# Chunks of 3, 4, 6 and 3 groups in the routing of a two-layer expert and graph kernel, the third chunk's last steps between the first items

**Profiler page.** How to read it: one execution, slowest core, us unless ns; L and a number is a source line. 1 busy time by engine, 2 the same in 40 slices (tenths; PEclk the granted TensorE clock), 3 DMA queues, 4 the chain that set the end, 5 groups by cost and what they waited for, 6 DMA issues and landing times.

```text
span 1394.8 us, 28447 instructions
## 1 busy us (share of the span) xinstructions
PE 1242.7 (89%) x7190; PEld 1010.5 (72%) x7191; DVE 795.4 (57%) x2186; ACT 530.5 (38%) x1084; POOL 566.4 (41%) x712
## 2 busy tenths in 40 slices
PE   7989997896999966999999999995899989898974
PEld 5555553785788855888888888884777777777762
DVE  2688878577634422444444444443577777777762
ACT  4656564441223311222333223331455444454530
POOL 3545776554454476033023202004445454454300
PEclk9999999899999987999999999998999999999996
DMA  9557665554565547344234333113257676676745
GB/s 310 165 165 231 205 193 174 178 157 146 161 192 160 190 162 214 98 146 143 83 116 143 102 98 98 55 54 98 82 162 204 201 215 184 207 212 192 193 116 172
DMA packets 172356, 222.33 MB, mean 159 GB/s; under 512 B 34176, under 2 KB 131200, under 8 KB 172288
## 3 DMA queue, kind: packets, MB, share of 16 engines
q1 hardware_dynamic: 133632, 129.29, 31.4%
q0 software_dynamic: 38656, 92.30, 21.7%
HBM read 159.00 MB, written 62.52 MB: 159 GB/s over the span
## 4 chain that ended last, share of the span: by engine, by line
PE 47%; DVE 7%; issue 3%; DMA 1%; POOL 1%; ACT 1%; SPq 1%; DVEq 0%; POOLq 0%
PE bank L1113 26%; PE bank L1203 8%; PE bank L1189 5%; PE bank L1241 4%; PE bank L1137 3%; DVE work L1750 2%; DVE w_lo L1825 1%; PE bank L1105 1%; PE bank L1215 1%; POOL work L754 1%; DVE st L1765 1%; DVE work L1757 1%; DVE w_lo L1831 1%; ACT xg L944 1%; DMA work<-xs_dram 0%
## 5 line engine op out<-in xcount | busy, mean ns | idle before, releaser
L881 ACT ACTIVATE hsT_hi<-bank 128x512 fp32r<-128x512 f32 x135 | 80.7, 598 | 375.4 <-PE bank L1137 372.4
L1674 DVE TENSOR_TENSOR work<-bank,work 128x512 f32<-128x512 f32 x135 | 93.4, 692 | 179.0 <-PE bank L1113 89.1
L1113 PE MATMUL bank<-w_hi,xsT_hi 128*128 x540 | 182.7, 420 | 0.0
L1203 PE MATMUL bank<-gw_sb,work 128*128 128x256 f32 x768 | 181.3, 386 | 0.0
L1113 PE MATMUL bank<-w_lo,xsT_hi 128*128 x540 | 171.0, 398 | 0.0
L1113 PE MATMUL bank<-w_hi,xsT_lo 128*128 x540 | 168.5, 393 | 0.0
L666 POOL DMA_DIRECT2D w_hi<-in_w x48 | 35.6, 758 | 298.2 <-PE bank L1113 296.3
L1203 PEld LDWEIGHTS bank<-gw_sb,work 128*128 128x128 f32 x768 | 141.7, 191 | 17.8 <-ACT work L939 0.2
L754 POOL DMA_INDIRECT work<-ys_dram,slot_now x128 | 124.2, 970 | 49.4 <-issue 36.0
L642 POOL DMA_INDIRECT xs_dram<-xg,slot_now x128 | 126.3, 987 | 38.2 <-issue 33.1
L1667 DVE TENSOR_TENSOR hsT_lo<-bank,hsT_hi 128x512 fp32r<-128x512 f32 x135 | 93.4, 692 | 76.6 <-ACT hsT_hi L881 75.7
(11 more groups left out here) (187 smaller groups left out, 2239.9 us busy)
## 6 DMA issues: line engine op xcount, KB each, us to landing
work<-in_we SPq DMA_DIRECT2D x128, 256.0 KB, 3.0
work<-in_w POOLq DMA_DIRECT2D x48, 512.0 KB, 4.4
w_hi<-in_w POOLq DMA_DIRECT2D x48, 512.0 KB, 5.6
work<-xs_dram SPq DMA_DIRECT2D x135, 128.0 KB
ys_dram<-work SPq DMA_DIRECT2D x135, 128.0 KB
work<-in_x SPq DMA_DIRECT2D x16, 512.0 KB, 5.5
x_dram<-work SPq DMA_DIRECT2D x16, 512.0 KB, 3.0
n_dram<-work SPq DMA_DIRECT2D x16, 512.0 KB, 3.4
```

Of the source, the lines that this page charges most:

```text
L881: act.activation(hsT_hi[:, i.slot], bank[0][:, :], ACT.Copy).then_inc(hsT_hi_ready, 1)
L1113: mm = pe.matmul(to, a[:, k * P:(k + 1) * P], w[:, ds(w_columns + k * n, n)], start=(a is hi and w is w_hi and k == 0), stop=(a is lo and ...
L1203: mm = pe.matmul(bank[2 + pair][:, j * D:(j + 1) * D], hT[:, 2 * pair + j, k], gw_sb[:, layer, k], start=(k == 0), stop=(k == KD - 1))
L1674: dve.tensor_tensor(h_sb[:, i.slot], bank[4 + i.slot][:, :], g_sb[:, i.slot], ALU.mult).then_inc(h_done, 1)
```

**Timings so far.**

| | before |
|---|---|
| median of 3 runs, us | 1399.48 |
| lowest, highest | 1394.93, 1406.48 |
| profiled execution, us | 1396.51 |
| its span, us | 1394.8 |
| mean granted TensorE clock | 0.962 |
| TensorE busy | 1242.7 us, 89% |
| VectorE busy | 795.4 us, 57% |
| GpSimd busy | 566.4 us, 41% |
| ScalarE busy | 530.5 us, 38% |

**Reference program.**

```python
x = x + gnn0(layernorm(x), adj, nodemask)     # node-softmax weights times v, per graph
x = x + ffn0(layernorm(x))                    # 8 experts, 2 for each token
x = x + gnn1(layernorm(x), adj)               # three graph layers
x = x + ffn1(layernorm(x))                    # one of 16 experts for each graph

def ffn0(x):
    scores = softmax(x @ wg + bg)
    w, experts = sparsemixer_eval(scores, E)  # top 2, weights from two masked softmaxes
    comb = sum(w[:, :, None] * (experts[:, :, None] == eids), axis=1)
    out = 0
    for e in range(8):
        h = gelu(x @ w1[e]) * (x @ w3[e])     # 256 -> 512
        out = out + comb[:, e:e+1] * (h @ w2[e])   # 512 -> 256
    return out
```

**Patch.** The chunks have 3, 4, 6 and 3 groups. The third chunk's routing begins one group later, and its last steps (second weights, ranks, slots) stand between the first items on VectorE, with its rank matmuls in bank 7 between them on TensorE. On GpSimd 6, 5, 5, 4, 4 and 0 tiles of it are scattered before the loads of weights 3 to 8 (it was 8, 4, 4, 4, 0 and 0). The second list's table is computed in two pieces, after one item each, and the steps behind it come one item later.

```diff
--- before.py
+++ after.py
@@ -40,7 +40,7 @@
 E1 = 16
 
 
-CHUNK_G = (3, 4, 5, 4)
+CHUNK_G = (3, 4, 6, 3)
 CHUNKS = len(CHUNK_G)
 CHUNK_T = tuple(GT * n for n in CHUNK_G)
 CHUNK_T0 = tuple(sum(CHUNK_T[0:i]) for i in range(CHUNKS))
@@ -284,7 +284,7 @@
         bank56 = ctx.enter_context(nc.psum_tensor("bank56", [P, 2, 512], F32))
         bank += [bank56[:, 0], bank56[:, 1]]
         bank.append(ctx.enter_context(nc.psum_tensor("bank7", [P, 512], F32)))
-        route_bank = (bank[1], bank[1], bank[1], bank[7])
+        route_bank = (bank[1], bank[1], bank[7], bank[7])
 
 
         consts_in = sem("consts_in")
@@ -411,8 +411,8 @@
         EARLY, CONSTS = 1, 10
         SCATTER_FROM = 7
         UNITS = (3, 3, 3, 3, 4, 4, 4, 4, 0)
-        TILES_BEFORE_LOAD = (8, 4, 4, 4, 0, 0)
-        ROUTE_AT = (4, 8, 13)
+        TILES_BEFORE_LOAD = (6, 5, 5, 4, 4, 0)
+        ROUTE_AT = (4, 8, 14)
         GATE_STEPS, EXP_AFTER = 10, 3
         blk = ctx.enter_context(nc.Block())
 
@@ -896,6 +896,7 @@
                 return body
 
             exp_w(GROUPS - 1)
+            route_exp_of(2, 2)
             norm_x1(GROUPS - 2)
             straight(0, 1, stage_f(True, False, False))
             norm_x1(GROUPS - 1)
@@ -1095,7 +1096,8 @@
             pe.wait_ge(tabled, 1)
             pe.sem_inc(y_mm, 1)
             pe.wait_ge(v_ready, TILES)
-            pe.wait_ge(rank_read, 3)
+            pe.wait_ge(rank_read, FIRST)
+            pe.wait_ge(p_col_done, GROUPS)
 
 
             def rows_transposes(i):
@@ -1161,6 +1163,7 @@
 
             straight(0, 1, stage_f(True, False, False))
             straight(1, 2, stage_f(True, True, False))
+            route_ranks(2)
             straight(2, 11, stage_f(True, True, True))
             route_ranks(3)
             straight(11, 12, stage_f(True, True, True))
@@ -1553,7 +1556,7 @@
                                                ALU.logical_shift_left))
                     dve.tensor_copy(y_slot.rearrange("p t c -> p (t c)"), y_at[:, 0]).then_inc(y_placed, 1)
 
-            def items(part):
+            def items_load(part):
 
                 n, at = PART_ITEMS[part], part * FI
                 past = tile_e[:, 0:n, :]
@@ -1563,17 +1566,22 @@
                 step(dve.tensor_reduce(count, past, AX.X, ALU.add))
                 step(dve.tensor_scalar(load_of[:, at:at + n], count, float(E0 - 1), float(part * E0 + 1),
                                        ALU.min, ALU.add))
+                step(dve.tensor_scalar(n_used[:, :], n_end[0:1, :], float(at + 1), None, ALU.add))
+                step(dve.tensor_tensor(n_used[:, :], n_used[:, :], const_of(f"last{part}", 1), ALU.max))
+                step(dve.tensor_scalar(used_at[:, part * E0:(part + 1) * E0], n_used[:, :],
+                                       float(1 + at + PART_ITEMS[part]), None, ALU.min))
+
+            def items_row(part):
+
+                n, at = PART_ITEMS[part], part * FI
+                past = tile_e[:, 0:n, :]
+                count = tile_f[:, 0:n]
                 step(dve.tensor_tensor(past, past, jump[0:1, :].unsqueeze(1).to_broadcast([1, n, E0]), ALU.mult))
                 step(dve.tensor_reduce(count, past, AX.X, ALU.add))
                 step(dve.tensor_tensor(count, count, const_of("item", 1)[:, 0:n], ALU.add))
                 if part:
                     step(dve.tensor_scalar(count, count, taken[0:1, 0:1], None, ALU.add))
-                step(dve.tensor_scalar(row_of[:, at:at + n], count, float(P), None, ALU.mult))
-
-                step(dve.tensor_scalar(n_used[:, :], n_end[0:1, :], float(at + 1), None, ALU.add))
-                step(dve.tensor_tensor(n_used[:, :], n_used[:, :], const_of(f"last{part}", 1), ALU.max))
-                dve.tensor_scalar(used_at[:, part * E0:(part + 1) * E0], n_used[:, :], float(1 + at + PART_ITEMS[part]),
-                                  None, ALU.min).then_inc(tabled, 1)
+                dve.tensor_scalar(row_of[:, at:at + n], count, float(P), None, ALU.mult).then_inc(tabled, 1)
 
             route = [Route(part) for part in range(CHUNKS)]
 
@@ -1610,7 +1618,8 @@
                 if now[3]:
                     now[3].slots()
                 if g == ROUTE_AT[1] + 4:
-                    items(0)
+                    items_load(0)
+                    items_row(0)
                 dot_w(GT * g)
                 if g >= 1:
                     prob(g - 1)
@@ -1694,12 +1703,17 @@
             sub_max(GROUPS - 1)
             stats_x1(GROUPS - 2)
             prob(GROUPS - 1)
-            route[2].slots()
             add_x1(GROUPS - 1)
             stats_x1(GROUPS - 1)
             straight(0, 1, stage_f(True, False, False))
+            route[2].near(1)
+            route[2].weigh(1)
             straight(1, 2, stage_f(True, True, False))
-            straight(2, 4, stage_f(True, True, True))
+            route[2].counts()
+            route[2].places()
+            straight(2, 3, stage_f(True, True, True))
+            route[2].slots()
+            straight(3, 4, stage_f(True, True, True))
             route[3].logits()
             straight(4, 5, stage_f(True, True, True))
             route[3].scores()
@@ -1724,13 +1738,16 @@
             straight(13, 14, stage_f(True, True, True))
             second_counts()
             straight(14, 15, stage_f(True, True, True))
-            items(1)
+            items_load(1)
             straight(15, 16, stage_f(True, True, True))
+            items_row(1)
+            straight(16, 17, stage_f(True, True, True))
             y_offsets()
             for k in range(4):
-                straight(16 + k, 17 + k, stage_f(True, True, True))
+                straight(17 + k, 18 + k, stage_f(True, True, True))
                 y_slots(4 * k, 4 * k + 4)
-            looped(dve, 20, ITEMS - 1, stage_f(True, True, True))
+            straight(21, 22, stage_f(True, True, True))
+            looped(dve, 22, ITEMS - 1, stage_f(True, True, True))
             straight(ITEMS - 1, ITEMS, stage_f(True, True, True))
             straight(ITEMS, ITEMS + 1, stage_f(False, True, True))
             straight(ITEMS + 1, ITEMS + 2, stage_f(False, False, True))
```

**After the run.** About level: a run takes 0.49% less time than it did.

| | before | after |
|---|---|---|
| median of 20 runs each, us | 1402.8 | 1395.13 |
| lowest, highest | 1394.93, 1411.76 | 1386.31, 1407.1 |
| ratio after/before | | 0.9951, 95% interval 0.9928 to 0.9973 |
| profiled execution, us (its span) | 1396.51 (1394.8) | 1392.2 (1390.5) |
| mean granted TensorE clock in it | 0.962 | 0.958 |

The account below looks back on a forecast made before the run. TensorE was taken to set the pace in the expert stage, at about 4.87 us an item, except at a few stalls; 11.0 + 2.5 + 1.5 = 15 us off 1399.5 gave 1384.5 us, range 1376 to 1393.

Parts of the forecast that it names:

- the shorter queue: TensorE's row wait at the second list's first item: 12 instead of 16 last-chunk tiles on GpSimd take 11.0 us off.
- The four moved tiles: GpSimd ahead of the weight load at 437.38 us: four tiles need 11.0 of its 14.59 us idle time.
- the late slots: GpSimd ahead of the load at 290.29 us: slots some 15 us later, partly paid by two tiles fewer (5.5 us).
- The start: Before the second item's transposes: VectorE's slot steps leave the first items' way, taking 2.5 us off a 5.02 us stall.
- The table: Second list's table in two pieces fits better under two items: 1.5 us off the 2.88 us wait at 328.37.
- GpSimd's weight splits: Splits of weights that slow VectorE would meet other steps, for no gain.
- the shift reaches the end whole: From the second list's first row to the kernel's end: the 11.0 us saved there stay saved, the stall shrinking to about 13 us.

**Why the prediction was right on the queue and wrong on the whole.**

The forecast was 1384.5 us, 15 us less than before: 11.0 us from four tiles fewer in the last queue of scatters, 2.5 us from slot steps taken off the way of the first items, 1.5 us from the table in two pieces. Measured were 7.7 us (1402.8 to 1395.13, medians of 20 runs, ratio 0.9951). Of the 10.6 us by which the forecast missed, 3.3 us are the kernel before, which took 1402.8 us and not the 1399.5 us that the forecast started from, 2.2 us were not gained by the end of the items, and 5.1 us were given back in the third stage.

**The main cause of what was gained: the shorter queue, right.** TensorE's wait for the first row of the second list fell from 24.14 to 12.01 us, as GpSimd's last scatters took 32.9 us for 12 tiles instead of 43.9 us for 16. With the four tiles alone put back the wait was 22.66 us and the kernel took 1405.13 us, 10 us more by the medians and some 8 by the ratios. The four moved tiles went into GpSimd's idle time: it still waited 3.37 us for TensorE at the load they stand ahead of (14.59 before), and 10.76 us at the third weights, where the late slots had left room.

**The start, a step that failed: 2.5 us forecast, nothing gained.** Slots, ranks and second weights did leave the stretch ahead of the first items, and the wait before the second item's transposes fell from 5.02 to 3.10 us. But a chunk of six groups is scored a group later, so its softmax, both choices and first weights, 18 operations on 24 tiles of about 0.35 us each, stand in the last group ahead of the first stage's last dot products (w_col), where 11 on 20 tiles stood before. TensorE's wait for them grew from 1.64 to 3.33 us, and its wait for those of the group ahead from 0.71 to 2.20 us. Over the last four groups its waits for VectorE add up to 9.2 us before and 9.1 us after. From a mark ahead of the changed steps the second item came after 52.3 to 52.4 us with the old chunks and after 52.8 to 53.8 us with the new; the difference goes with a lower clock of TensorE that no run ties to the change. The prediction named the longer steps and still took half of the 5.02 us.

**The table: right, a little under.** 1.5 us forecast. The wait fell from 2.88 to 0.45 us; with the table in one piece again it was 2.90. Of the 6.56 us wait behind the slot steps 5.64 remained: GpSimd's weight splits (335.59 to 342.59 us) now slow the offset steps instead, the first three of which took 1.81, 2.29 and 2.26 us, where undisturbed ones take 0.17. That they would only meet other steps was forecast. The Trainium skill has this contention on the page "GPSIMD Engine Reference", section "Specifications": the two engines share their SBUF interfaces, and VectorE instructions in a 2-port performance mode or with two SBUF inputs contend. The trace agrees for the two with two inputs (2.29 and 2.26 us). The first, a plain copy of 128x8, took 1.81 us; in which mode it ran the trace doesn't show.

**The sum up to the end of the items: 15 us forecast, 12.8 us measured.** With the third stage left out the two kernels took 966.86 and 954.10 us. The queue and the table gave a little more than forecast, the start nothing.

**The step that failed most: "the shift reaches the end whole".** It didn't. Full kernel less the same kernel without its third stage is 435.9 us before and 441.0 us after, so the third stage, whose steps are the same, gives back about 5 us. The main cause that the runs show is where VectorE's code lies. Two items' steps now stand ahead of VectorE's item loop instead of in it, which makes its program 13 instructions longer (waits included) ahead of its loop of the third stage. At that loop's jump back VectorE then waits 3.13 us for nothing but its own instructions (51 packets on the fetch queue instead of 45), TensorE waits 5.50 us instead of 2.08, and its next 16 matmuls run at half clock (3.78 us instead of 2.05). The kernel before with two items' steps taken out of VectorE's item loop, the same work in the same order, had the same wait (3.82 us) and was slower by 6 us (1406.19 against 1400.02, ratio 1.0051, interval 1.0029 to 1.0073). The kernel after with its table in one piece, whose program is as long as before, had no such wait. With the loop of the kernel after written out the wait was gone too, and the kernel took 1381.32 us. The rival, that the third stage suffers because TensorE rested 12 us less, falls: the kernel with a 22.66 us wait had the 3.3 us wait at the jump too.

The Trainium skill states the rule on its page "Runtime: NRT & Kernel Launch", section "Instruction fetch mechanics": "Branching breaks sequential prefetch", and a taken branch whose target isn't in the window then held forces a DMA fetch first. The traces agree in the place of the wait, the fetch packets and its end when the jump is gone. What size the window has can't be read from the placements tried here.

**What stays open.** Half-clock groups also come without the wait at the jump. Behind the third stage's first groups the trace of the kernel before has one, that of the kernel after three, that with the four tiles put back seven (one of them ahead of the jump), that with the table in one piece six from 1135.66 us on and no wait at all, and that with the loop written out none. Of the kernel after's 20 runs the three fastest (1386 to 1388 us) had a mean granted clock of 0.961 to 0.966, the five over 1400 us 0.948 to 0.957. Writing out the loop gained 12 to 14 us, more than the fetch wait and the clock behind it account for in one trace (5.7 us). It also took out the loop's register instructions, so whether these, or smaller hitches of VectorE at other places of the loop, set the half clock off was not separated. The kernel before was not run with its loop written out, so how much of its own 435.9 us is of this kind is not known.

**What to carry to other kernels.**

A wait at the end of a chain of small indirect transfers is priced per transfer: move units into the idle time of the issuing engine ahead of its other waits, and the wait falls by nearly their whole price (2.74 us a tile forecast, 10.65 us for four measured). Before a local gain is carried to the end, ask whether the edit lengthens an engine's program ahead of a loop: a few instructions more or fewer can put a fetch at the jump, which cost 6 us here, half of what the items had gained, and a loop of only two turns is worth trying written out. Where two variants differ by less than one per cent, cut the kernel after the changed part and time both halves: here the cut kernels showed 12.8 us at a spread of 3.6, the full ones 7.7 us at a spread of 21. And add up all waits of a stretch that steps were moved within: here the longest fell by 1.9 us and their sum by 0.1.

**What the runs showed of the hardware that was not expected.**

- A jump back over some 370 VectorE instructions (200 of work, the rest waits and register instructions) costs nothing or 3.1 to 3.8 us, by a shift of the program by 12 or 13 instructions.
- Behind such a wait TensorE runs at the lower clock. In all three traces with it the next 16 matmuls were slow: in the kernel after they took 3.78 us at a granted clock of 0.50, after 5.50 us of idle time, instead of 2.05 us at 1.00 after 2.08 us (1.2 instead of 2.4 GHz). In the trace with the four tiles put back slow matmuls came again in the next groups (2.59 and 3.52 us for the 16), so that these took over 25 us instead of 24. On the page "TensorE: Matmul & The Clock Gate", Part 1, the Trainium skill has the clock gate at one of two rates by the array's activity; the matmuls at 2.05 and 3.78 us agree with that.
- The spread of the full kernels' runs, 17 to 21 us in 20 runs, went with one loop of VectorE: six runs with it written out spread over 3.7 us.
